# Token-shift differences as steps of their own, V and Q products inside attention, ScalarE for the high part of V

**Trace summary.** How to read it: one execution, slowest core, us unless ns; L and a number is a source line. 1 busy time by engine, 2 the same in 40 slices (tenths; PEclk the granted TensorE clock), 3 DMA queues, 4 the chain that set the end, 5 groups by cost and what they waited for, 6 DMA issues and landing times.

```text
span 2178.2 us, 46085 instructions; the slowest of 8 cores (2165.2 to 2178.2 us)
## 1 busy us (share of the span) xinstructions
PE 1950.7 (90%) x18060; PEld 1595.3 (73%) x18060; DVE 1017.4 (47%) x1835; ACT 662.5 (30%) x1820; POOL 529.6 (24%) x535
## 2 busy tenths in 40 slices
PE   0698998789999998879999999779999999887897
PEld 0677886677888886768898877658886787565765
DVE  4645545563643414544562513645481431464612
ACT  2543344233322214322332313323232222331320
POOL 3304101341422301332421401332340410133300
PEclk9999998899999999789999999889999999888999
DMA  4656492032323242031324232031333313201022
GB/s 118 202 172 186 139 287 101 2 116 98 125 89 117 79 155 79 2 116 66 133 74 156 79 123 104 8 120 40 132 101 116 117 40 117 78 2 62 17 78 43
DMA packets 44676, 217.20 MB, mean 100 GB/s; under 512 B 3274, under 2 KB 19886, under 8 KB 34222
## 3 DMA queue, kind: packets, MB, share of 16 engines
q1 hardware_dynamic: 44462, 214.26, 28.8%
HBM read 176.43 MB, written 37.82 MB: 98 GB/s over the span
## 4 chain that ended last, share of the span: by engine, by line
PE 75%; DVE 12%; issue 5%; POOL 4%; ACT 2%; DMA 1%; DVEq 0%; SPq 0%; POOLq 0%; ACTq 0%
PE ps L513 23%; PE ps L514 23%; PE ps L515 23%; PE ps L579 2%; DVE T L679 1%; DVE PT L850 1%; DVE mx L822 1%; POOL Al L1084 1%; DVE PT L852 1%; DVE T L676 1%; PE ps L539 1%; PE ps L563 1%; DVE M L720 1%; DVE M L710 1%; PE ps L555 1%
## 5 line engine op out<-in xcount | busy, mean ns | idle before, releaser
L513 PE MATMUL ps<-Ah,wsl 128*128 128x200 bf16 (+2 forms) x4096 | 1136.1, 277 | 105.2 <-POOL Al L1084 96.2
L514 PE MATMUL ps<-Ah,wsl 128*128 128x200 bf16 (+2 forms) x4096 | 1135.8, 277 | 0.0
L515 PE MATMUL ps<-Al,wsl 128*128 128x200 bf16 (+2 forms) x4096 | 1134.7, 277 | 0.0
L513 PEld LDWEIGHTS ps<-Ah,wsl 128*128 128x128 bf16 x4096 | 406.0, 99 | 189.9 <-issue 110.0
L514 PEld LDWEIGHTS ps<-Ah,wsl 128*128 128x128 bf16 x4096 | 404.6, 99 | 82.3 <-issue 3.3
L515 PEld LDWEIGHTS ps<-Al,wsl 128*128 128x128 bf16 x4096 | 404.5, 99 | 81.6 <-issue 1.1
L513 PE MATMUL ps<-Bh,wsl 128*128 128x200 bf16 (+2 forms) x1024 | 282.6, 276 | 10.8 <-DVE wsl L638 10.8
L514 PE MATMUL ps<-Bh,wsl 128*128 128x200 bf16 (+2 forms) x1024 | 282.6, 276 | 0.0
L515 PE MATMUL ps<-Bl,wsl 128*128 128x200 bf16 (+2 forms) x1024 | 282.5, 276 | 0.0
L1102 POOL TENSOR_TENSOR M<-M,ri 100x1000 f32<-100x1000 f32 (+1 forms) x42 | 77.4, 1842 | 549.0 <-DVE ri L837 548.4
L744 DVE TENSOR_TENSOR kt<-kt 128x200 f32<-128x200 f32 (+2 forms) x128 | 61.0, 476 | 256.6 <-ACT kt L957 256.6
(11 more groups left out here) (86 smaller groups left out, 2044.7 us busy)
## 6 DMA issues: line engine op xcount, KB each, us to landing
wsl<-sc_fr SPq DMA_DIRECT2D x14, 2048.0 KB, 9.3
wsl<-sc_fk SPq DMA_DIRECT2D x14, 2048.0 KB, 9.3
wsl<-sc_fv SPq DMA_DIRECT2D x14, 2048.0 KB, 8.7
wsl<-sc_K SPq DMA_DIRECT2D x6, 2048.0 KB, 9.2
wsl<-sc_Q SPq DMA_DIRECT2D x6, 2048.0 KB, 8.6
wsl<-sc_V SPq DMA_DIRECT2D x6, 2048.0 KB, 9.2
wsl<-sc_O SPq DMA_DIRECT2D x6, 2048.0 KB, 8.6
sc_fr<-wsl SPq DMA_DIRECT2D x2, 2048.0 KB, 13.0
```

Of the source, the lines that this page charges most:

```text
L513: t.o.matmul(out, wpart(slot, 0, ci, d0), hi, start=(ci == 0), stop=False)
L514: t.o.matmul(out, wpart(slot, 1, ci, d0), hi, start=False, stop=False)
L515: ins = t.o.matmul(out, wpart(slot, 0, ci, d0), lo, start=False, stop=(ci == NCH - 1))
```

**Timings so far.**

| what | us |
|---|---|
| time, median of 3 | 2192.92 (2179.36 to 2220.75) |
| the profiled execution's own time | 2180.11 |
| its span, slowest core | 2178.2 |
| TensorE busy | 1950.7 (90%) |
| VectorE busy | 1017.4 (47%) |
| ScalarE busy | 662.5 (30%) |
| GpSimd busy | 529.6 (24%) |

**Reference program.**

```python
x = x + 0.5 * ffn(layernorm(x), W_r, W_k, W_v, mu_r, mu_k)
x = x + attn(layernorm(x), Wq, bq, Wk, bk, Wv, bv, Wo, bo)
x = x + 0.5 * ffn(layernorm(x), W_r, W_k, W_v, mu_r, mu_k)

def ffn(x, ...):
    x_prev = x shifted by one token, zero ahead of the first
    xr = mu_r * x + (1 - mu_r) * x_prev
    xk = mu_k * x + (1 - mu_k) * x_prev
    return sigmoid(xr @ W_r.T) * (square(relu(xk @ W_k.T)) @ W_v.T)

def attn(x, ...):
    # 16 heads of 64; a query sees its own chunk of 10 tokens
    # and what lies up to 25 tokens to its left
    q, k, v = x @ W.T + b for each; out = softmax(q k.T / 8 + mask) v
    return out @ Wo.T + bo
```

**Change tried.**

- The difference of the normalised input and its shifted self, made by GpSimd, was the first part of a `mix` step; it is now a step `dif`. The first two stand right behind the normalisation, the others two mixes ahead.
- In attention the second half of the V products took two steps in each of the first four slots. Now it takes one in each of these and two in each of the next two. In superblocks 1 to 3 the last four steps of Q of the second half stand at the end of the first four slots; they were ahead of attention. Transposes and scores wait only for the V and Q chunks that they read.
- The transposes of V come one slot later. Their high part is copied from PSUM by ScalarE (before: VectorE), and VectorE makes the low part.
- The statistics of the second feed-forward, first half, stand in the last slot of attention; they were behind the first O step that follows it.
- At the start: all weight parts of the first piece are requested ahead of the second half of x; the sums of the second half and the whole split of weight piece 1 stand ahead of the first projection; GpSimd makes the low parts of pieces 0 and 3 (before: VectorE); the host lays the weights out so that a part is one run of 4 KB on each partition (before: two runs of 2 KB).

```diff
+    def dif(i, ph, h, c):
+        return [("dif", i, ph, h, c)]
+
     def mix(i, ph, h):
-        return [("mix", i, ph, h, c) for c in range(4)]
+
+        return [[("mix", i, ph, h, c)] + (dif(i, ph, h, c + 2) if c < 2 else []) for c in range(4)]
+
+    def normdif(i, ph, h):
+        return norm(i, ph, h) + dif(i, ph, h, 0) + dif(i, ph, h, 1)
...
-    order = [("xload", 0, 0), ("setup",), ("wstage", 0), ("xload", 0, 1), ("wstage", 1),
-             ("wstage", 2), ("wstage", 3)]
-    order += s0 + w0[:2] + stat(0, "f1", 0) + w0[2:] + norm(0, "f1", 0)
-    order += weave(mix(0, "f1", 0), sums(0, 1))
+    order = [("xload", 0, 0), ("setup",)] + [("wstage", q) for q in range(4)] + [("xload", 0, 1)]
+    order += s0 + w0[:2] + stat(0, "f1", 0) + w0[2:] + normdif(0, "f1", 0) + flat(mix(0, "f1", 0))
...
-            order += w1[:2]
+            order += w1[:2] + sums(0, 1) + w1[2:]
             order += place(proj(0, 0, 0) + proj(0, 1, 0),
-                           {0: w1[2:3] + stat(0, "f1", 1), 1: w1[3:], 2: norm(0, "f1", 1), 3: w2[:2], 4: w2[2:],
-                            6: mix(0, "f1", 1)[:1], 8: w3[:2] + mix(0, "f1", 1)[1:2], 9: w3[2:],
-                            10: mix(0, "f1", 1)[2:3], 12: mix(0, "f1", 1)[3:]})
+                           {1: w2[:2], 2: w2[2:], 3: w3[:2], 4: w3[2:], 5: stat(0, "f1", 1),
+                            6: normdif(0, "f1", 1), 7: mb[0], 9: mb[1], 11: mb[2], 13: mb[3]})
...
-        order += proj(i, 3, 1) + proj(i, 4, 1) + [("vcarry_in", i)] + proj(i, 5, 0)
+        qb = proj(i, 4, 1)
+
+        cut = NCH if i == 0 else 4
+        order += proj(i, 3, 1) + qb[:cut] + [("vcarry_in", i)] + proj(i, 5, 0)
...
-        vb, oa = proj(i, 5, 1), proj(i, 6, 0)
+        vb, oa, qb = proj(i, 5, 1), proj(i, 6, 0), qb[cut:]
         for u in range(n + 2):
-            dense = []
+            dense, end = [], []
             if u < 4:
+                end = [qb.pop(0)] if qb else []
+                dense = [vb.pop(0)]
+            elif u < 6:
                 dense = [vb.pop(0), vb.pop(0)]
-            elif u >= 6:
+            else:
                 left = n + 2 - u
...
-            if u < n:
-                order.append(("vt", i, u // 2, u % 2))
+            if 1 <= u <= n:
+                order.append(("vt", i, (u - 1) // 2, (u - 1) % 2))
+            if u == n + 1:
+                order += stat(i, "f2", 0)
             if u >= 2:
                 order.append(("pv", i, (u - 2) // 2, u % 2))
-        assert not vb and not oa
+            order += end
...
-        order += place(proj(i, 6, 1), chain(stat(i, "f2", 0), norm(i, "f2", 0), mix(i, "f2", 0), 0, 1))
+        order += place(proj(i, 6, 1), chain([], normdif(i, "f2", 0), mix(i, "f2", 0), -1, 1))
```

```diff
+    def wlo_by(n):
+
+        return wlo_p if n in (0, 3) else wlo_v
...
-            n = blk_no(i, b)
-            if n >= 2:
-                v.wait_ge(*pv_m.at(*ununit(2 * n - 3)))
...
-            v.o.tensor_copy(out=Vh[n % 2][0:nk, g * 512:(g + 1) * 512],
-                            in_=bank(step)[0:nk, :]).then_inc(*al_v.tick("vth", i, b, g))
-            v.wait_ge(*al_v.now())
+            v.wait_ge(*ah_a.at("vt", i, b, g))
             v.o.tensor_tensor(out=Vl[n % 2][0:nk, g * 512:(g + 1) * 512], in0=bank(step)[0:nk, :],
...
+        elif kind == "vt":
+            _, i, b, g = step
...
+            if n >= 2:
+                s.wait_ge(*pv_m.at(*ununit(2 * n - 4 + g)))
...
+            s.wait_ge(*vt_m.at(i, b, g))
+            s.o.copy(out=Vh[n % 2][0:nk, g * 512:(g + 1) * 512],
+                     in_=bank(step)[0:nk, :]).then_inc(*ah_a.tick("vt", i, b, g))
...
-        elif kind == "mix":
+        elif kind == "dif":
...
-            s.o.dma_start(out=stg[q % NSTG].rearrange("p (c t) -> p c t", c=2),
-                          in_=w_d[w][256 * p:256 * (p + 1), 512 * g:512 * (g + 1)
-                                     ].rearrange("(c p) t -> p c t", p=128)
+            s.o.dma_start(out=stg[q % NSTG], in_=w_d[w][:, 4096 * g + 1024 * p:4096 * g + 1024 * (p + 1)]
                           ).then_inc(*st_in[q % NSTG].tick(q))
```

More of the change, by code:

```diff
@@ L153, in place @@
     def place(dense, at):
-        out = []
+        out = list(at.get(-1, []))
         for n, d in enumerate(dense):
@@ L163, in chain, with flat @@
         for k, m in enumerate(mx):
-            at.setdefault(first + 2 + gap * k, []).append(m)
+            at.setdefault(first + 2 + gap * k, []).extend(m)
         return at
+    def flat(lists):
+        return [x for one in lists for x in one]
     w0, s0 = wsplit(0), sums(0, 0)
-    order = [("xload", 0, 0), ("setup",), ("wstage", 0), ("xload", 0, 1), ("wstage", 1),
-             ("wstage", 2), ("wstage", 3)]
-    order += s0 + w0[:2] + stat(0, "f1", 0) + w0[2:] + norm(0, "f1", 0)
-    order += weave(mix(0, "f1", 0), sums(0, 1))
+    order = [("xload", 0, 0), ("setup",)] + [("wstage", q) for q in range(4)] + [("xload", 0, 1)]
+    order += s0 + w0[:2] + stat(0, "f1", 0) + w0[2:] + normdif(0, "f1", 0) + flat(mix(0, "f1", 0))
     for i in range(NSUP):
@@ L175, in build_order @@
         nblk = len(blocks(i))
+        mb = mix(i, "f1", 1)
         if i == 0:
             w1, w2, w3 = wsplit(1), wsplit(2), wsplit(3)
-            order += w1[:2]
+            order += w1[:2] + sums(0, 1) + w1[2:]
             order += place(proj(0, 0, 0) + proj(0, 1, 0),
-                           {0: w1[2:3] + stat(0, "f1", 1), 1: w1[3:], 2: norm(0, "f1", 1), 3: w2[:2], 4: w2[2:],
-                            6: mix(0, "f1", 1)[:1], 8: w3[:2] + mix(0, "f1", 1)[1:2], 9: w3[2:],
-                            10: mix(0, "f1", 1)[2:3], 12: mix(0, "f1", 1)[3:]})
-        else:
-            order += place(proj(i, 0, 0) + proj(i, 1, 0),
-                           chain([], norm(i, "f1", 1), mix(i, "f1", 1), 0, 2))
+                           {1: w2[:2], 2: w2[2:], 3: w3[:2], 4: w3[2:], 5: stat(0, "f1", 1),
+                            6: normdif(0, "f1", 1), 7: mb[0], 9: mb[1], 11: mb[2], 13: mb[3]})
+        else:
+            order += place(proj(i, 0, 0) + proj(i, 1, 0), chain([], normdif(i, "f1", 1), mb, -1, 2))
         order += proj(i, 0, 1) + proj(i, 1, 1)
         order += proj(i, 2, 0)
-        order += place(proj(i, 2, 1), chain(stat(i, "at", 0), norm(i, "at", 0), split(i, 0), 1, 0))
+        order += place(proj(i, 2, 1), chain(stat(i, "at", 0), norm(i, "at", 0), [split(i, 0)], 1, 0))
         order += place(proj(i, 3, 0) + proj(i, 4, 0),
-                       chain(stat(i, "at", 1), norm(i, "at", 1), split(i, 1), 1, 1))
-        order += proj(i, 3, 1) + proj(i, 4, 1) + [("vcarry_in", i)] + proj(i, 5, 0)
+                       chain(stat(i, "at", 1), norm(i, "at", 1), [[k] for k in split(i, 1)], 1, 1))
+        qb = proj(i, 4, 1)
+        cut = NCH if i == 0 else 4
+        order += proj(i, 3, 1) + qb[:cut] + [("vcarry_in", i)] + proj(i, 5, 0)
         n = 2 * nblk
-        vb, oa = proj(i, 5, 1), proj(i, 6, 0)
+        vb, oa, qb = proj(i, 5, 1), proj(i, 6, 0), qb[cut:]
         for u in range(n + 2):
-            dense = []
+            dense, end = [], []
             if u < 4:
+                end = [qb.pop(0)] if qb else []
+                dense = [vb.pop(0)]
+            elif u < 6:
                 dense = [vb.pop(0), vb.pop(0)]
-            elif u >= 6:
+            else:
                 left = n + 2 - u
@@ L212, in build_order @@
             order += dense[1:]
-            if u < n:
-                order.append(("vt", i, u // 2, u % 2))
+            if 1 <= u <= n:
+                order.append(("vt", i, (u - 1) // 2, (u - 1) % 2))
+            if u == n + 1:
+                order += stat(i, "f2", 0)
             if u >= 2:
                 order.append(("pv", i, (u - 2) // 2, u % 2))
-        assert not vb and not oa
+            order += end
+        assert not vb and not oa and not qb
         order += [("carry", i)]
-        order += place(proj(i, 6, 1), chain(stat(i, "f2", 0), norm(i, "f2", 0), mix(i, "f2", 0), 0, 1))
+        order += place(proj(i, 6, 1), chain([], normdif(i, "f2", 0), mix(i, "f2", 0), -1, 1))
         if not last:
@@ L222, in build_order @@
         order += place(proj(i, 7, 0) + proj(i, 8, 0),
-                       chain(stat(i, "f2", 1), norm(i, "f2", 1), mix(i, "f2", 1), 1, 2))
+                       chain(stat(i, "f2", 1), normdif(i, "f2", 1), mix(i, "f2", 1), 1, 2))
         order += proj(i, 7, 1)
@@ L230, in build_order @@
             order += [("ystore", i, 0)]
+            ma = mix(i + 1, "f1", 0)
             order += place(proj(i, 9, 1),
-                           {0: norm(i + 1, "f1", 0), 1: mix(i + 1, "f1", 0)[:1], 2: mix(i + 1, "f1", 0)[1:2],
-                            3: stat(i + 1, "f1", 1) + mix(i + 1, "f1", 0)[2:3], 4: mix(i + 1, "f1", 0)[3:]})
+                           {0: normdif(i + 1, "f1", 0), 1: ma[0], 2: ma[1],
+                            3: stat(i + 1, "f1", 1) + ma[2], 4: ma[3]})
         order += [("ystore", i, 1)]
@@ L302, in build_nc @@
```

(58 more changed lines are left out.)

**Effect.** The edit saved 3.2% of the run time.

| | before | after |
|---|---|---|
| time of the runs made with the change | 2179.36 to 2349.84 us, median 2206.84 | 2111.54 to 2125.51 us, median 2114.03 |
| ratio | | 0.968 (95% interval 0.9601 to 0.976) |
| profiled execution: time, span | 2180.11, 2178.2 us | 2115.73, 2114.2 us |
| TensorE busy | 1950.7 us (90%) | 1948.2 us (92%) |

The kernel is faster by 3.2%. The ratio leaves out the two slowest executions of the kernel before (2220.75 and 2349.84 us), since executions so far above the others come with a lower clock on one die; so it isn't the ratio of the two medians. The chip of the first experiments gave the unaltered changed kernel 2110.82 us against 2178.9 us: 0.9685 (0.9657 to 0.9713).

The account below looks back on a forecast made before the run. TensorE, busy for 90% of the span, bounds the kernel, leaving its idle time and lowered clock to win. Start 15, second feed-forward 22, attention 20 and clock 8 sum to 65 us, from about 2190 to 2125 us, range 2080 to 2172 us.

Parts of the forecast that it names:

- The start, predicted at 15 us: First 140 us: of 68 us of TensorE waits, 15 us come off through reordered sums, differences and weight pieces.
- the long first wait of TensorE: First 140 us: TensorE waits 46.1 us for the last GpSimd low part of the mix, counted among the 68 us.
- Second feed-forward, predicted at 22 us: Ahead of the second feed-forward: the 10.6 us wait for GpSimd falls to about 5 in each of four superblocks.
- Attention, predicted at 20 us: Attention of each superblock: V and Q work in the slots covers 5 of about 18 us of waits, four times.
- the clock at 8 us: TensorE's clock around the waits: fewer gaps give back perhaps 2 us in each superblock, 8 us in all.
- The wait that the prediction named as the largest: Attention: 6.0 us per superblock at the transposes of V, the largest of its short waits.
- VectorE's relief: Attention: VectorE gives one copy per unit to ScalarE; counted within the 5 us per superblock, no size of its own.
- its strongest case against: Attention: exponentials wait behind ScalarE's copy, Q runs at lower clock; 29 us lost, 2205 us; no separate chance given.
- The sum, 65 us: Whole kernel: gains of start, second feed-forward, attention and clock together, taking about 2190 us to 2125 us.
- the other terms, forecast at 50 us together: Beyond the start: second feed-forward 22 us, attention 20 us and clock 8 us.

Follow-up runs that it names:

- the first experiments: Four kernels on one chip: the changed kernel unaltered, and with V and Q, the second feed-forward, or VectorE's high-part copy put back; kernel before there 2178.9 us.

**Why the prediction was right, and where its terms missed.**

**What bounds the kernel.** The prediction said that TensorE bounds it, and that only its idle time and lowered clock can be won. That held: in the median of the cores TensorE is idle for 175.0 us of 2102.8 instead of 219.3 of 2172.7, and the same matmuls take 1926.2 us instead of 1951.8. So 44.3 us came from waits and 25.6 us from the clock.

**The main cause.** The gain comes from two things of similar size. Spreading V's steps over the first six slots of attention instead of four, with four Q steps in superblocks 1 to 3, is one: with V and Q put back alone the kernel took 2149.0 us instead of 2110.8 us, 38.2 us more, about half of it idle time (18.5 us) and half a lower clock (19.9 us of busy time). Most of it seems to be V's place: with Q alone put back, attention and what lies ahead of it took 8 us more in superblocks 1 to 3 than in a kernel with the changed attention on the same chip. Readying the second feed-forward earlier (its statistics in the last slot of attention, its differences ahead of the mixes) is the other: with this alone put back it took 2140.8 us, 29.9 us more, of which 26.1 us is idle time. The sum, 68.1 us, is what the whole change gave on that chip. That the two are all of it is not shown: they were never put back together, and by stretches of the kernel their effects don't add up to the whole: to the end of attention of superblock 2 the change gained 15.1 us and the two show 5.9, behind the last attention it gained 7.2 us and they show 12.8.

**The start, predicted at 15 us: this step failed.** The prediction took the long first wait of TensorE as time to be won. The first wait did fall, from 45.1 to 27.8 us, yet attention began 4.6 us later than before (321.1 us instead of 316.5), with TensorE 2.8 us longer idle and 2.8 us longer busy up to there. The second half of the first feed-forward was not looked at: GpSimd's last low part for it ended at 113.9 us before and at 115.1 us after. TensorE came to it sooner and waited 23.3 us, where it had waited 46.1 - 45.1 = 1.0 us. The cause is the order of the list: the second half's statistics stood behind all parts of weight pieces 2 and 3, and a part landed only at 77 us. With only the order changed, the statistics and differences ahead of them and the first mix ahead of piece 3, the low part ended at 99.1 us, the wait was 3.7 us, and attention began 15.5 us earlier (14.3 us earlier than in a kernel with the changed start on the same chip). The prediction has GpSimd take over four pieces; it was two pieces, eight parts. What these, the earlier requests and the longer rows of the weights each did is not separated by any run. A wait's length is the gain only up to the next thing that is needed, and here that came no earlier.

**Second feed-forward, predicted at 22 us: right mechanism, a bit small.** The wait of 10.6 us became 1.6 us at its longest (predicted: about 5). The measured worth was 29.9 us over four superblocks: with this part put back TensorE's waits for GpSimd's low part came to 101.0 us instead of 66.3 us over the span, 34.7 us more, while waits for other steps got some us shorter, and TensorE's idle time in all was 26.1 us longer. The term was a quarter too small, since nearly the whole wait went and not half of it. (The differences run two mixes ahead, not one as the prediction has it.)

**Attention, predicted at 20 us and the clock at 8 us: right mechanism, sizes off.** The prediction expected the new work to cover 5 of 18 us of waits in each superblock, and gave the clock 2 us. In attention of superblock 0, with no Q step in it, putting V back left 10.2 us idle instead of 7.4 us, 2.8 us; the same matmuls took 72.9 us at a clock of 0.86 instead of 66.1 us at 0.98, 6.8 us. So there the clock is more than twice the waits. Over the whole kernel the two are about equal, 19.9 and 18.5 us. In part the gain in clock is lost again: in the 80 us behind that attention the changed kernel ran at a mean of 0.91 over the cores and the one with V and Q put back at 0.94. So the mis-sized term is the clock: 8 us predicted for the whole change, 25.6 us measured, against 57 us predicted and 44.3 us measured for the waits. The wait that the prediction named as the largest, at the transposes of V, stayed (30.1 us before, 35.9 us after); the one that fell was at the transposes of the probabilities, 23.2 to 6.2 us. The Trainium skill, in "TensorE: Matmul & The Clock Gate", section "What's actually happening", says that the clock is throttled unless the engine's activity releases it; these two stretches agree, with 0.86 where 10.2 us were idle and 0.98 where 7.4 us were. The sum of idle time alone does not give the clock, though: in the 80 us behind attention of superblock 0, core 0, the changed kernel was 11.6 us idle and ran at 0.85, and the one with V and Q put back was 11.7 us idle and ran at 0.95.

**ScalarE's copy.** The prediction counted VectorE's relief among the reasons for attention's gain, and its strongest case against was that ScalarE's copy holds up the exponentials. Neither is seen: with the copy given back to VectorE the kernel took 2107.6 us, 3.2 us less than the changed one, with intervals that overlap.

The sum, 65 us, came close to the 68.1 us measured by luck: the start was forecast at 15 us of gain and lost 4.6, and the other terms, forecast at 50 us together, gave 72.6.

**What to carry to other kernels.**

A long wait at the head of a pipeline is worth what the next needed thing allows: look for the second consumer (here the other half's low part, due at 114 us either way) before counting the first wait as gain. Where engines take work in a fixed order, put nothing that waits for a transfer ahead of what something else waits for. In a stretch with many small waits, dense work in the empty slots can be worth about twice the idle time that it fills, if the clock of the matmuls has been falling there (here 18.5 us of idle time and 19.9 us of busy time). To see it, cut both traces at the same matmuls, compare busy time as well as idle time, take in the stretch behind, where part of it can be lost again, and look at all cores: the slowest one can be slow for a reason of its own.

**What the runs showed of the hardware.**

Some cores kept a clock of 0.81 through dense work. The kernel with the second half's statistics moved ahead of the weight pieces, core 2 and then core 0 of the same die, from 110 to 250 us (range, length, busy us of PE, PEld, DVE, ACT, POOL, each with its instructions, then clock, DMA share, GB/s):

```profile
110.00:250.00 140.00, 139.50 (x1085) 114.78 (x1084) 71.62 (x106) 52.26 (x94) 32.89 (x36) 0.81 0.60 181
...
110.00:250.00 140.00, 132.29 (x1197) 111.58 (x1195) 73.71 (x112) 55.06 (x99) 33.17 (x36) 0.98 0.60 181
```

On core 2 TensorE is busy nearly without a gap, and the clock, full at 2.4 GHz, stays at 0.81 of it for 140 us, the same in each 20 us from 110 to 190 us. Core 3 did the same. Cores 0 and 1, as busy from 100 to 150 us, had 0.97 and 1.00 there and 1.00 from 150 to 200 us. Near the end of the same execution it was the other way round, from 2000 to 2090 us, core 0 and then core 2:

```profile
2000.00:2090.00 90.00, 90.00 (x567) 60.15 (x566) 19.71 (x42) 9.22 (x19) 0.00 (x0) 0.81 0.10 35
...
2000.00:2090.00 90.00, 90.00 (x667) 62.53 (x666) 21.01 (x44) 10.63 (x22) 0.00 (x0) 1.00 0.16 57
```

Core 1 did as core 0, and core 3 as core 2. So it came to cores in pairs, 2 and 3 or 0 and 1. Cores 2 and 3 had no wait of 23 us ahead of the early stretch, so that wait is not what it takes; cores 2 and 3 of the changed kernel had the wait and the same 0.81 from 140 to 200 us, in one of its two traced executions. The first score matmul of the kernel with the statistics moved came at 318.9 and 318.8 us on cores 2 and 3, and between 300.5 and 308.3 us on the others. The Trainium skill, in "TensorE: Matmul & The Clock Gate", section "Seeing it yourself", tells of a peak-current limiter that holds a whole die at 13/16, 81.2%, once three of its cores run dense matmuls. The level agrees with 0.81. The rest doesn't agree here: two cores of the die were at 0.97 to 1.00 meanwhile, with all four busy throughout, and in both traced executions of the changed kernel the clock of all eight cores was 1.00 from 500 to 780 us, with TensorE busy for 279.9 of 280 us. What sets it is open.

GpSimd's low part of a weight took 2.12 us for 128 x 1024 numbers, VectorE's 1.22 us for the same.
